# Attention with a residual on one core: loads of whole batches, and a new order of the first batches

## The chip, the cores and the metric

One core of a Trainium2 chip. The metric is the device time of one execution in microseconds (us), median of several executions.

## The reference

Attention in float32 over 32 batches of 512 x 512, with a bias that depends on the batch's stage, and a residual. Keys and values are the same array.

```python
bias = braak_embed[braak_stages][..., None]          # (32, 512, 1)
q = query + bias                                     # query = x
attn = jnp.einsum('bsd,btd->bst', q, key)            # key = value = f
attn = jax.nn.softmax(attn, axis=-1)
return x + jnp.einsum('bst,btd->bsd', attn, value)
```

## The kernel before

The work is cut into 128 tiles of 128 query rows, four to a batch. Every float32 product is made of three fp32r products of high and low parts (hi x hi, hi x lo, lo x hi), so a tile takes 12 matmuls for its scores and 12 for its values. ScalarE makes the high parts and the exponentials, VectorE the low parts of queries, keys and probabilities, the maximum, the 32 x 32 transposes and the result, and GpSimd adds the bias to the queries and makes the low parts of the values. SyncE issues every DMA: in each step the four moves of the probabilities of a tile between partitions, the store of an earlier tile, and one 256 KB tile each of queries, values, keys and residual, into rings of eight tiles. The engines run in steps of one tile, each with a fixed lead or lag in its own order, and wait for each other by semaphores. The first steps are written out by hand, in an order of their own on each engine.

Of the kernel before, what the change touches and what calls it, by code (L numbers as in the profile page):

```python
# [6 lines left out]
F32 = mybir.dt.float32  # L7
# [6 lines left out]
Q = 32  # L14
# [6 lines left out]

LOAD_K, LOAD_Q, LOAD_V, LOAD_X = 8, 6, 5, 2
# [6 lines left out]
def attention(nc, x, x_t, f, f_t, stage, embed, out):  # L29
    B, S, D = x.shape  # L30
# [4 lines left out]
    ROUNDS = (N - LOAD_K - FIRST) // UNROLL  # L35
# [4 lines left out]

    scratch = nc.dram_tensor("bias_rows", [B, S], F32).ap()
# [4 lines left out]
    q_sb = sb("q_sb", [P, 8, C, P])  # L46
    k_sb = sb("k_sb", [P, 8, S])
    v_sb = sb("v_sb", [P, 8, D])
    x_sb = sb("x_sb", [P, 8, D])
# [24 lines left out]
    onehot = sb("onehot", [STAGES, B])  # L74
# [23 lines left out]
    q_loaded = [sem(f"q_loaded{n}") for n in range(8)]  # L98
    k_loaded = [sem(f"k_loaded{n}") for n in range(8)]
    v_loaded = [sem(f"v_loaded{n}") for n in range(8)]  # L100
    x_loaded = [sem(f"x_loaded{n}") for n in range(8)]
# [32 lines left out]

    def run_steps(eng, step, first=0):

        for c in range(first, FIRST):
            step(0, c)
        with eng.Fori(0, ROUNDS) as m:
            for c in range(FIRST, FIRST + UNROLL):  # L140
                step(m, c)
        for c in range(FIRST, LAST + 1 - UNROLL * ROUNDS):
            step(ROUNDS, c)

    with nc.Block() as block:

        @block.sync
        def _(sp):
# [12 lines left out]
            def load_queries(m, c):  # L161
                if exists(m, c):
                    sp.dma_start(q_sb[:, c % 8, :, :], x_t[2 * m + c // C, c % C, :, :, :]  # L163
                                 ).then_inc(q_loaded[c % 8], 16)

            def load_keys(m, c):
                if exists(m, c):
                    sp.dma_start(k_sb[:, c % 8, :], f_t[2 * m + c // C, c % C, :, :]).then_inc(k_loaded[c % 8], 16)  # L168

            def load_values(m, c):  # L170
                if exists(m, c):
                    sp.dma_start(v_sb[:, c % 8, :], f[2 * m + c // C, P * (c % C):P * (c % C) + P, :]  # L172
                                 ).then_inc(v_loaded[c % 8], 16)

            def load_residual(m, c):
                if exists(m, c):
                    sp.dma_start(x_sb[:, c % 8, :], x[2 * m + c // C, P * (c % C):P * (c % C) + P, :]  # L177
                                 ).then_inc(x_loaded[c % 8], 16)

            def load_bias(m, b):  # L180
                if exists(m, C * b):
                    sp.dma_start(bias[:, b % 2, :, :],  # L182
                                 scratch[bass.ds(2 * m + b, 1), :].broadcast_to([P, S])
                                 ).then_inc(bias_loaded[b % 2], 16)

# [10 lines left out]

            def step(m, c):

                q_lo_before, v_lo_before = count(m, c + LOAD_Q - 7), count(m, c + LOAD_V - 7)
                k_lo_before, q_before = count(m, c + LOAD_K - 7), count(m, c - c % C + C - FIRST_Q)  # L200
                out_now = count(m, c - LAG_STORE + 1)
                pT_before, exp_now = count(m, c - 3), count(m, c + 1)


                if exists(m, c + LOAD_Q):
                    reach(qlo_done, q_lo_before)
                if exists(m, c + LOAD_V):
                    reach(vlo_done, v_lo_before)
                if exists(m, c + LOAD_K):
                    reach(klo_done, k_lo_before)  # L210
                if exists(m, c - LAG_STORE):
                    reach(out_done, out_now)

                if c % C == 1 and exists(m, c - 1 + 2 * C):
                    reach(q_ready, q_before)

                if exists(m, c):
                    reach(pT_done, pT_before)
                    reach(exp_done, exp_now)
                move_probabilities(m, c)  # L220
                store(m, c - LAG_STORE)
                load_queries(m, c + LOAD_Q)
                load_values(m, c + LOAD_V)
                load_keys(m, c + LOAD_K)
                load_residual(m, c + LOAD_X)
                if c % C == 1:
                    load_bias(m, c // C + 2)
# [4 lines left out]
            load_keys(0, 0)  # L232
            load_queries(0, 0)
            load_keys(0, 1)
            load_keys(0, 2)
            load_keys(0, 3)
            load_queries(0, 1)
            load_queries(0, 2)
            load_values(0, 0)
            load_values(0, 1)  # L240
            load_keys(0, 4)
            load_keys(0, 5)
            load_queries(0, 3)
            load_values(0, 2)
            sp.wait_ge(rows_ready, 1)
            sp.dma_start(scratch, rows_sb[:, :]).then_inc(rows_stored, 16)
            load_values(0, 3)
            sp.wait_ge(exp_done, 1)
            move_probabilities(0, 0)
            load_keys(0, 6)  # L250
            load_queries(0, 4)
            load_keys(0, 7)
            load_values(0, 4)
            load_queries(0, 5)
            sp.wait_ge(rows_stored, 16)
            sp.wait_ge(exp_done, 2)
            move_probabilities(0, 1)
            load_bias(0, 1)
            load_residual(0, 0)
            load_residual(0, 1)  # L260
            sp.wait_ge(klo_done, 2)
            sp.wait_ge(q_ready, C - FIRST_Q)
            for c in range(2):
                load_queries(0, c + LOAD_Q)
                load_values(0, c + LOAD_V)
                load_keys(0, c + LOAD_K)
                load_residual(0, c + LOAD_X)
            load_bias(0, 2)
# [5 lines left out]
        def _(pool):  # L274
# [3 lines left out]
            def add_bias(m, c):  # L278
                if not exists(m, c):
                    return  # L280
                if c % C == 0 or (isinstance(m, int) and UNROLL * m + c == FIRST_Q):
                    wait(pool, bias_loaded[c // C % 2], m, 16, 16 * (c // 8 + 1))
                wait(pool, q_loaded[c % 8], m, 16, 16 * (c // 8 + 1))
                rows = bias[:, c // C % 2, c % C, :].rearrange("p (n s) -> p n s", n=1).broadcast_to([P, C, P])
                pool.tensor_tensor(q_sb[:, c % 8, :, :], q_sb[:, c % 8, :, :], rows, ALU.add).then_inc(q_ready, 1)  # L285

            def low_values(m, c):
# [4 lines left out]
                pool.tensor_tensor(v_lo[:, half, n, :], v_sb[:, c % 8, :], v_hi[:, half, n, :].bitcast(F32),  # L292
                                   ALU.subtract).then_inc(vlo_done, 1)

            def step(m, c):
                add_bias(m, c + LEAD_BIAS)
                low_values(m, c + LEAD_V_LO)


            add_bias(0, FIRST_Q)  # L300
            low_values(0, 0)
            add_bias(0, 3)
            run_steps(pool, step)

        @block.scalar
        def _(act):
            def high_queries(m, c):
# [3 lines left out]
                if isinstance(m, int) and UNROLL * m + c < FIRST_Q:  # L311
                    wait(act, first_q_ready, 0, 0, c + 1)
                else:
                    wait(act, q_ready, m, 8, c + 1 - FIRST_Q)
                wait(act, scores_done, m, 8, c - 3)
                act.activation(q_hi[:, c % 4, :, :], q_sb[:, c % 8, :, :], ACT.Copy).then_inc(qhi_done, 1)

            def high_keys(m, c):
# [4 lines left out]
                wait(act, k_loaded[c % 8], m, 16, 16 * (c // 8 + 1))  # L323
                if n == 0:
                    wait(act, scores_done, m, 8, 4 * (b - 1))
                act.activation(k_hi[:, b % 2, n, :], k_sb[:, c % 8, :], ACT.Copy).then_inc(khi_done, 1)  # L326

            def high_values(m, c):
# [4 lines left out]
                wait(act, v_loaded[c % 8], m, 16, 16 * (c // 8 + 1))  # L333
                if n == 0:
                    wait(act, values_done, m, 8, 4 * (b - 1))
                act.activation(v_hi[:, b % 2, n, :], v_sb[:, c % 8, :], ACT.Copy).then_inc(vhi_done, 1)  # L336
# [17 lines left out]
            def step(m, c):  # L354
                exponentials(m, c)
                high_probabilities(m, c - LAG_PT)
                high_keys(m, c + LEAD_K_HI)
                high_queries(m, c + LEAD_Q_HI)
                high_values(m, c + LEAD_V_HI)

            high_keys(0, 0)
            high_keys(0, 1)
            high_queries(0, 0)
            high_keys(0, 2)

            act.wait_ge(bias_in_psum, 1)
            act.activation(bias[:, 0, :, :], ps_bias[:, :], ACT.Copy).then_inc(bias_loaded[0], 16)
            high_keys(0, 3)
            high_queries(0, 1)
            act.wait_ge(rows_in_psum, 1)  # L370
            act.activation(rows_sb[:, :], ps_rows[:B, :], ACT.Copy).then_inc(rows_ready, 1)
            high_values(0, 0)
            high_values(0, 1)
            high_queries(0, 2)
            high_keys(0, 4)
            high_keys(0, 5)
# [3 lines left out]
        def _(dve):  # L380
            def add_first_bias(c, rows):

                dve.wait_ge(q_loaded[c], 16)
                dve.tensor_tensor(q_sb[:, c, :, :], q_sb[:, c, :, :],
# [8 lines left out]
            def low_queries(m, c):  # L393
                if exists(m, c):
                    low(m, c, q_lo[:, c % 4, :, :], q_sb[:, c % 8, :, :], q_hi[:, c % 4, :, :], qlo_done, qhi_done)

            def low_keys(m, c):
                if exists(m, c):
                    half, n = c // C % 2, c % C
                    low(m, c, k_lo[:, half, n, :], k_sb[:, c % 8, :], k_hi[:, half, n, :], klo_done, khi_done)  # L400
# [31 lines left out]
            def result(m, c):  # L432
# [3 lines left out]
                wait(dve, x_loaded[c % 8], m, 16, 16 * (c // 8 + 1))  # L436
# [139 lines left out]
```

## Time and profile before

| | before |
|---|---|
| median of 3 runs | 751.1 us (749.59 to 753.68) |
| profiled execution | 750.92 us, span 749.0 us |
| TensorE busy with matmuls | 717.9 us (96%) |
| VectorE busy | 571.7 us (76%) |
| ScalarE, GpSimd busy | 376.5 us, 377.7 us (50% each) |
| DMA | 209.78 MB, mean 280 GB/s, 87.1% of 16 engines |
| granted TensorE clock | 0.986 of full speed |

The span is the stretch between the first and the last record of the profiled execution. Busy time is the time in which at least one instruction of an engine ran.

### The profile page before, as it was taken

Reading aid. Unit: us, or ns where it says so; the run is one execution under the profiler, and the core shown is the slowest. Engines: PE = TensorE matmul, PEld = TensorE weight load, DVE = VectorE, ACT = ScalarE, POOL = GpSimd, SP = SyncE. Lnnn points to the kernel's source line nnn. Section 1 sums busy time; section 2 is a strip of 40 time slices with the busy share of each in tenths; the row PEclk is TensorE's granted clock in tenths of the full one; section 3 lists DMA queues with packets and bytes.
Section 4 is the critical chain, followed back from the end, with each engine's and each line's share of the span. In section 5 each row is a group of like instructions: output and inputs, shape, how many; then the busy total and the mean of one; then the engine's idle time right before and its main releaser. Section 6 shows DMA issues by size and latency. Waiting matters only on the chain.

```text
span 749.0 us, 12641 instructions
## 1 busy us (share of the span) xinstructions
PE 717.9 (96%) x3085; PEld 581.7 (78%) x3085; DVE 571.7 (76%) x904; ACT 376.5 (50%) x771; POOL 377.7 (50%) x260
## 2 busy tenths in 40 slices
PE   8399999999999999999999999999999999999998
PEld 5278888888787887778787878787788788787786
DVE  5368778888778777887788778787778777778764
ACT  4445545454554554645555554554555454554541
POOL 3364445455456455555555555545546455545530
PEclk9689999999999999999999999999999999999999
DMA  6778899898999999999898888888999999988873
GB/s 214 262 225 285 297 282 295 283 298 284 295 291 286 294 288 293 292 297 292 277 305 289 290 297 282 292 291 294 291 293 298 275 305 288 293 285 288 276 231 112
DMA packets 170439, 209.78 MB, mean 280 GB/s; under 512 B 18962, under 2 KB 84498, under 8 KB 170424
## 3 DMA queue, kind: packets, MB, share of 16 engines
q1 hardware_dynamic: 170424, 209.61, 87.1%
q8 instruction: 6, 0.10, 0.1%
q14 instruction: 9, 0.07, 0.0%
HBM read 142.36 MB, written 33.62 MB: 235 GB/s over the span
## 4 chain that ended last, share of the span: by engine, by line
PE 37%; SPq 37%; issue 10%; DMA 6%; POOL 5%; ACT 3%; DVE 1%; POOLq 0%; ACTq 0%; DVEq 0%
SPq L189 20%; PE ps_o L490 19%; PE ps_s L490 18%; SPq L194 4%; SPq L172 3%; SPq L163 3%; POOL v_lo L292 3%; SPq L177 3%; SPq L168 3%; DMA k_sb<-in_fside_t 3%; POOL q_sb L285 2%; DMA q_sb<-in_x_t 2%; DMA pb_sb<-p_sb 1%; ACT p_sb L351 1%; SPq L182 1%
## 5 line engine op out<-in xcount | busy, mean ns | idle before, releaser
L285 POOL TENSOR_TENSOR q_sb<-q_sb,bias 128x512 f32<-128x512 f32 x126 | 167.8, 1332 | 331.7 <-DMA q_sb<-in_x_t 316.2
L292 POOL TENSOR_TENSOR v_lo<-v_sb,v_hi 128x512 fp32r<-128x512 f32 x128 | 214.2, 1674 | 16.7 <-ACT v_hi L336 16.6
L490 PE MATMUL ps_o<-v_lo,pT_hi 128*128 128x512 f32 x512 | 203.1, 397 | 14.5 <-POOL v_lo L292 14.2
L326 ACT ACTIVATE k_hi<-k_sb 128x512 fp32r<-128x512 f32 x128 | 80.7, 631 | 254.0 <-DMA k_sb<-in_fside_t 196.1
L490 PE MATMUL ps_o<-v_hi,pT_hi 128*128 128x512 f32 x512 | 200.8, 392 | 6.8 <-DVE pT_lo L391 6.5
L490 PE MATMUL ps_s<-k_hi,q_hi 128*128 128x512 f32 x512 | 201.0, 393 | 4.9 <-DVE q_lo L391 4.4
L490 PE MATMUL ps_s<-k_hi,q_lo 128*128 128x512 f32 x512 | 201.0, 393 | 0.0
L490 PE MATMUL ps_s<-k_lo,q_hi 128*128 128x512 f32 x512 | 200.8, 392 | 0.0
L490 PE MATMUL ps_o<-v_hi,pT_lo 128*128 128x512 f32 x512 | 200.3, 391 | 0.0
L429 DVE STREAM_TRANSPOSE ps_pT<-pb_sb 128x512 f32<-128x512 f32 x128 | 92.7, 724 | 74.3 <-DMA pb_sb<-p_sb 74.0
L391 DVE TENSOR_TENSOR q_lo<-q_sb,q_hi 128x512 fp32r<-128x512 f32 x128 | 143.6, 1122 | 0.2
L490 PEld LDWEIGHTS ps_o<-v_lo,pT_hi 128*128 128x128 f32 x512 | 96.6, 189 | 44.2 <-POOL v_lo L292 24.7
L413 DVE TENSOR_REDUCE negmax<-ps_s 128x1 f32<-128x512 f32 x128 | 87.9, 687 | 51.9 <-PE ps_s L490 50.9
L351 ACT ACTIVATE p_sb<-ps_s,negmax 128x512 f32<-128x512 f32 x128 | 86.5, 676 | 71.9 <-DVE negmax L413 71.7
L490 PEld LDWEIGHTS ps_o<-v_hi,pT_hi 128*128 128x128 f32 x512 | 96.6, 189 | 28.9 <-DVE pT_lo L391 8.5
L490 PEld LDWEIGHTS ps_s<-k_hi,q_hi 128*128 128x128 f32 x512 | 97.1, 190 | 26.9 <-DVE q_lo L391 5.2
L391 DVE TENSOR_TENSOR pT_lo<-ps_pT,pT_hi 128x512 fp32r<-128x512 f32 x128 | 88.5, 691 | 32.4 <-ACT pT_hi L344 24.4
L490 PEld LDWEIGHTS ps_s<-k_hi,q_lo 128*128 128x128 f32 x512 | 97.1, 190 | 20.5 <-DVE q_lo L391 0.4
L490 PEld LDWEIGHTS ps_s<-k_lo,q_hi 128*128 128x128 f32 x512 | 97.0, 189 | 20.3
L490 PEld LDWEIGHTS ps_o<-v_hi,pT_lo 128*128 128x128 f32 x512 | 96.6, 189 | 19.3
L391 DVE TENSOR_TENSOR k_lo<-k_sb,k_hi 128x512 fp32r<-128x512 f32 x128 | 92.1, 720 | 7.2 <-ACT k_hi L326 7.2
L440 DVE SCALAR_TENSOR_TENSOR o_sb<-ps_o,rowinv,x_sb 128x512 f32<-128x512 f32 x128 | 93.2, 728 | 5.4 <-PE ps_o L490 5.3
(28 smaller groups left out, 292.8 us busy)
## 6 DMA issues: line engine op xcount, KB each, us to landing
k_sb<-in_fside_t SPq DMA_DIRECT2D x128, 256.0 KB, 4.3
q_sb<-in_x_t SPq DMA_DIRECT2D x128, 256.0 KB, 2.9
v_sb<-in_fside SPq DMA_DIRECT2D x128, 256.0 KB, 3.3
pb_sb<-p_sb SPq DMA_DIRECT2D x512, 64.0 KB, 3.1
x_sb<-in_x SPq DMA_DIRECT2D x128, 256.0 KB, 4.7
out<-o_sb SPq DMA_DIRECT2D x128, 256.0 KB, 2.7
bias<-bias_rows SPq DMA_DIRECT2D x31, 256.0 KB, 4.8
bias_rows<-rows_sb SPq DMA_DIRECT2D x1, 64.0 KB, 2.9
```

Source lines behind the costliest of these rows:

```text
L163: sp.dma_start(q_sb[:, c % 8, :, :], x_t[2 * m + c // C, c % C, :, :, :]).then_inc(q_loaded[c % 8], 16)
L189: sp.dma_start(pb_sb[Q * a:Q * a + Q, c % 4, :, :], p_sb[:, c % 4, P * a:P * a + P]).then_inc(moved[c % 4], 16)
L194: sp.dma_start(out[2 * m + c // C, P * (c % C):P * (c % C) + P, :], o_sb[:, c % 4, :]).then_inc(stored[c % 4], 16)
L285: pool.tensor_tensor(q_sb[:, c % 8, :, :], q_sb[:, c % 8, :, :], rows, ALU.add).then_inc(q_ready, 1)
L292: pool.tensor_tensor(v_lo[:, half, n, :], v_sb[:, c % 8, :], v_hi[:, half, n, :].bitcast(F32), ALU.subtract).then_inc(vlo_done, 1)
L326: act.activation(k_hi[:, b % 2, n, :], k_sb[:, c % 8, :], ACT.Copy).then_inc(khi_done, 1)
L351: act.activation(p_sb[:, c % 4, :], ps_s[c % 4][:, :], ACT.Exp, bias=negmax[:, c % 4:c % 4 + 1], accum_out=rowsum[:, c % 4:c % 4 + 1]).the ...
L391: dve.tensor_tensor(dst, src, hi.bitcast(F32), ALU.subtract).then_inc(done, 1)
L413: dve.reduce_max(negmax[:, c % 4:c % 4 + 1], ps_s[c % 4][:, :], axis=AX.X, negate=True).then_inc(max_done, 1)
L429: dve.transpose(ps_pT[c % 2][:, :, :].rearrange("p c (j r) -> p r c j", r=C), pb_sb[:, c % 4, :, :].rearrange("p r (c u) -> p r c u", u=Q) ...
L440: dve.scalar_tensor_tensor(o_sb[:, c % 4, :], ps_o[c % 2][:, :], rowinv[:, c % 8:c % 8 + 1], x_sb[:, c % 8, :], ALU.mult, ALU.add).then_in ...
L490: last = pe.matmul(bank, lhs, rhs, start=(n == 0), stop=(n == len(terms) - 1))
```

## The change

The four rings of loads hold two whole batches each. A batch's keys, queries, values or residual come in one transfer of 1 MB whose rows are 8 KB per partition; the arrays in DRAM are laid out for it on the host. SyncE issues one such transfer in each step, behind the moves of a tile and ahead of the store: keys in phase 0 of a batch, residual and bias rows in phase 1, queries in phase 2, values in phase 3. The first batch's keys come in four transfers and its values in one, issued by ScalarE; its queries come in four from SyncE, with the second batch's keys right behind them. The product that makes the bias rows is split into high and low fp32r parts, with seven idle matmuls around it in place of nine ahead of it. GpSimd makes the low part of the values ahead of the bias add of the same step, and ScalarE makes the high parts of all four value tiles of the first batch ahead of the first exponential. Scores of the first tile of a batch wait for the low parts of its keys.

```diff
-    q_sb = sb("q_sb", [P, 8, C, P])
-    k_sb = sb("k_sb", [P, 8, S])
-    v_sb = sb("v_sb", [P, 8, D])
-    x_sb = sb("x_sb", [P, 8, D])
+    q_sb = sb("q_sb", [P, 2, C, C, P])
+    k_sb = sb("k_sb", [P, 2, C, S])
+    v_sb = sb("v_sb", [P, 2, C, D])
+    x_sb = sb("x_sb", [P, 2, C, D])
...
+    def load(eng, dst, src, b0, m, loaded):
+
+        eng.dma_start(dst, src[2 * m + b0, :, :, :]).then_inc(loaded, 16)
...
-            def load_queries(m, c):
-                if exists(m, c):
-                    sp.dma_start(q_sb[:, c % 8, :, :], x_t[2 * m + c // C, c % C, :, :, :]
-                                 ).then_inc(q_loaded[c % 8], 16)
-
-            def load_keys(m, c):
-                if exists(m, c):
-                    sp.dma_start(k_sb[:, c % 8, :], f_t[2 * m + c // C, c % C, :, :]).then_inc(k_loaded[c % 8], 16)
-
-            def load_values(m, c):
-                if exists(m, c):
-                    sp.dma_start(v_sb[:, c % 8, :], f[2 * m + c // C, P * (c % C):P * (c % C) + P, :]
-                                 ).then_inc(v_loaded[c % 8], 16)
-
-            def load_residual(m, c):
-                if exists(m, c):
-                    sp.dma_start(x_sb[:, c % 8, :], x[2 * m + c // C, P * (c % C):P * (c % C) + P, :]
-                                 ).then_inc(x_loaded[c % 8], 16)
-
-            def load_bias(m, b):
-                if exists(m, C * b):
-                    sp.dma_start(bias[:, b % 2, :, :],
-                                 scratch[bass.ds(2 * m + b, 1), :].broadcast_to([P, S])
-                                 ).then_inc(bias_loaded[b % 2], 16)
...
+            def load_batch(m, c):
+
+                b, phase = c // C, c % C
+                if phase == 0 and exists(m, c + 2 * C):
+                    load(sp, k_sb[:, b % 2, :, :], f_t, b + 2, m, k_loaded[b % 2])
+                if phase == 1 and exists(m, c):
+                    load(sp, x_sb[:, b % 2, :, :], x_p, b, m, x_loaded[b % 2])
+                if phase == 1 and exists(m, c + 2 * C):
+                    sp.dma_start(bias[:, b % 2, :, :], scratch[bass.ds(2 * m + b + 2, 1), :].broadcast_to([P, S])
+                                 ).then_inc(bias_loaded[b % 2], 16)
+                if phase == 2 and exists(m, c + 2 * C):
+                    load(sp, q_sb[:, b % 2, :, :, :].rearrange("p j n s -> p j (n s)"), x_t_rows, b + 2, m,
+                         q_loaded[b % 2])
+                if phase == 3 and exists(m, c + 2 * C):
+                    load(sp, v_sb[:, b % 2, :, :], f_p, b + 2, m, v_loaded[b % 2])
+
             def step(m, c):
 
-                q_lo_before, v_lo_before = count(m, c + LOAD_Q - 7), count(m, c + LOAD_V - 7)
-                k_lo_before, q_before = count(m, c + LOAD_K - 7), count(m, c - c % C + C - FIRST_Q)
-                out_now = count(m, c - LAG_STORE + 1)
-                pT_before, exp_now = count(m, c - 3), count(m, c + 1)
-
-
-                if exists(m, c + LOAD_Q):
+                phase = c % C
+                pT_before, exp_now, out_now = count(m, c - 3), count(m, c + 1), count(m, c - LAG_STORE + 1)
+                k_lo_before, q_before = count(m, c + C), count(m, c - 1 + C - FIRST_Q)
+                q_lo_before, v_lo_before = count(m, c + 2), count(m, c + 1)
+
+
+                if phase == 0 and exists(m, c + 2 * C):
+                    reach(klo_done, k_lo_before)
+                if phase == 1 and exists(m, c + 2 * C):
+                    reach(q_ready, q_before)
+                if phase == 2 and exists(m, c + 2 * C):
                     reach(qlo_done, q_lo_before)
-                if exists(m, c + LOAD_V):
+                if phase == 3 and exists(m, c + 2 * C):
                     reach(vlo_done, v_lo_before)
-                if exists(m, c + LOAD_K):
-                    reach(klo_done, k_lo_before)
                 if exists(m, c - LAG_STORE):
                     reach(out_done, out_now)
-
-                if c % C == 1 and exists(m, c - 1 + 2 * C):
-                    reach(q_ready, q_before)
 
                 if exists(m, c):
                     reach(pT_done, pT_before)
                     reach(exp_done, exp_now)
                 move_probabilities(m, c)
+                load_batch(m, c)
                 store(m, c - LAG_STORE)
-                load_queries(m, c + LOAD_Q)
-                load_values(m, c + LOAD_V)
-                load_keys(m, c + LOAD_K)
-                load_residual(m, c + LOAD_X)
-                if c % C == 1:
-                    load_bias(m, c // C + 2)
 
             sp.dma_start(stage_i[:, :], stage.rearrange("(n b) -> n b", n=1).broadcast_to([STAGES, B])
...
             sp.dma_start(embed_sb[:, :], embed).then_inc(embed_loaded, 16)
-            load_keys(0, 0)
-            load_queries(0, 0)
-            load_keys(0, 1)
-            load_keys(0, 2)
-            load_keys(0, 3)
-            load_queries(0, 1)
-            load_queries(0, 2)
-            load_values(0, 0)
-            load_values(0, 1)
-            load_keys(0, 4)
-            load_keys(0, 5)
-            load_queries(0, 3)
-            load_values(0, 2)
+            for j in range(C):
+                sp.dma_start(q_sb[:, 0, j, :, :], x_t[0, :, j, :, :]).then_inc(first_q_loaded[j], 16)
+            load(sp, k_sb[:, 1, :, :], f_t, 1, 0, k_loaded[1])
             sp.wait_ge(rows_ready, 1)
             sp.dma_start(scratch, rows_sb[:, :]).then_inc(rows_stored, 16)
-            load_values(0, 3)
             sp.wait_ge(exp_done, 1)
+            sp.wait_ge(klo_done, C)
             move_probabilities(0, 0)
-            load_keys(0, 6)
-            load_queries(0, 4)
-            load_keys(0, 7)
-            load_values(0, 4)
-            load_queries(0, 5)
+            load(sp, q_sb[:, 1, :, :, :].rearrange("p j n s -> p j (n s)"), x_t_rows, 1, 0, q_loaded[1])
             sp.wait_ge(rows_stored, 16)
+            sp.dma_start(bias[:, 1, :, :], scratch[1:2, :].broadcast_to([P, S])).then_inc(bias_loaded[1], 16)
             sp.wait_ge(exp_done, 2)
             move_probabilities(0, 1)
-            load_bias(0, 1)
-            load_residual(0, 0)
-            load_residual(0, 1)
-            sp.wait_ge(klo_done, 2)
+            load(sp, v_sb[:, 1, :, :], f_p, 1, 0, v_loaded[1])
+            load_batch(0, 0)
             sp.wait_ge(q_ready, C - FIRST_Q)
-            for c in range(2):
-                load_queries(0, c + LOAD_Q)
-                load_values(0, c + LOAD_V)
-                load_keys(0, c + LOAD_K)
-                load_residual(0, c + LOAD_X)
-            load_bias(0, 2)
+            load_batch(0, 1)
             run_steps(sp, step, first=2)
...
             def add_bias(m, c):
-                if not exists(m, c):
-                    return
-                if c % C == 0 or (isinstance(m, int) and UNROLL * m + c == FIRST_Q):
-                    wait(pool, bias_loaded[c // C % 2], m, 16, 16 * (c // 8 + 1))
-                wait(pool, q_loaded[c % 8], m, 16, 16 * (c // 8 + 1))
-                rows = bias[:, c // C % 2, c % C, :].rearrange("p (n s) -> p n s", n=1).broadcast_to([P, C, P])
-                pool.tensor_tensor(q_sb[:, c % 8, :, :], q_sb[:, c % 8, :, :], rows, ALU.add).then_inc(q_ready, 1)
+
+                if not exists(m, c):
+                    return
+                b, j = c // C, c % C
+                if is_start(m, c, C - 1):
+                    pool.wait_ge(bias_loaded[0], 16)
+                    pool.wait_ge(first_q_loaded[j], 16)
+                elif j == 0:
+                    wait(pool, bias_loaded[b % 2], m, 16, 16 * (b // 2 + 1))
+                    wait(pool, q_loaded[b % 2], m, 16, 16 * ((b + 1) // 2))
+                tile = q_sb[:, b % 2, j, :, :]
+                rows = bias[:, b % 2, j, :].rearrange("p (n s) -> p n s", n=1).broadcast_to([P, C, P])
+                pool.tensor_tensor(tile, tile, rows, ALU.add).then_inc(q_ready, 1)
 
             def low_values(m, c):
                 if not exists(m, c):
                     return
                 half, n = c // C % 2, c % C
                 wait(pool, vhi_done, m, 8, c + 1)
-                pool.tensor_tensor(v_lo[:, half, n, :], v_sb[:, c % 8, :], v_hi[:, half, n, :].bitcast(F32),
+                pool.tensor_tensor(v_lo[:, half, n, :], v_sb[:, half, n, :], v_hi[:, half, n, :].bitcast(F32),
                                    ALU.subtract).then_inc(vlo_done, 1)
 
             def step(m, c):
+                if not is_start(m, c + LEAD_V_LO, C - 1):
+                    low_values(m, c + LEAD_V_LO)
                 add_bias(m, c + LEAD_BIAS)
-                low_values(m, c + LEAD_V_LO)
-
-
-            add_bias(0, FIRST_Q)
+
+            add_bias(0, 2)
             low_values(0, 0)
             add_bias(0, 3)
+            for n in range(1, C):
+                low_values(0, n)
             run_steps(pool, step)
...
             def high_keys(m, c):
 
                 if not exists(m, c):
                     return
                 b, n = c // C, c % C
-                wait(act, k_loaded[c % 8], m, 16, 16 * (c // 8 + 1))
+                if is_start(m, c, C - 1):
+                    act.wait_ge(first_k_loaded[n], 16)
+                elif n == 0:
+                    wait(act, k_loaded[b % 2], m, 16, 16 * ((b + 1) // 2))
+                    wait(act, scores_done, m, 8, 4 * (b - 1))
+                act.activation(k_hi[:, b % 2, n, :], k_sb[:, b % 2, n, :], ACT.Copy).then_inc(khi_done, 1)
+
+            def high_values(m, c):
+
+                if not exists(m, c):
+                    return
+                b, n = c // C, c % C
                 if n == 0:
-                    wait(act, scores_done, m, 8, 4 * (b - 1))
-                act.activation(k_hi[:, b % 2, n, :], k_sb[:, c % 8, :], ACT.Copy).then_inc(khi_done, 1)
-
-            def high_values(m, c):
-
-                if not exists(m, c):
-                    return
-                b, n = c // C, c % C
-                wait(act, v_loaded[c % 8], m, 16, 16 * (c // 8 + 1))
-                if n == 0:
+                    wait(act, v_loaded[b % 2], m, 16, 16 * (b // 2 + 1))
                     wait(act, values_done, m, 8, 4 * (b - 1))
-                act.activation(v_hi[:, b % 2, n, :], v_sb[:, c % 8, :], ACT.Copy).then_inc(vhi_done, 1)
...
                 high_probabilities(m, c - LAG_PT)
-                high_keys(m, c + LEAD_K_HI)
+                if is_start(m, c, 1):
+                    if c == 1:
+                        for n in range(C, C + LEAD_K_HI - 2):
+                            high_keys(0, n)
+                else:
+                    high_keys(m, c + LEAD_K_HI)
                 high_queries(m, c + LEAD_Q_HI)
-                high_values(m, c + LEAD_V_HI)
-
+                if not is_start(m, c + LEAD_V_HI, C - 1):
+                    high_values(m, c + LEAD_V_HI)
+
+            for n in range(C):
+                act.dma_start(k_sb[:, 0, n, :], f_t[0, :, n, :]).then_inc(first_k_loaded[n], 16)
+            load(act, v_sb[:, 0, :, :], f_p, 0, 0, v_loaded[0])
+            act.wait_ge(embed_loaded, 16)
+            act.activation(embed_hi[:, :], embed_sb[:, :], ACT.Copy).then_inc(embed_hi_done, 1)
             high_keys(0, 0)
+            high_queries(0, 0)
             high_keys(0, 1)
-            high_queries(0, 0)
+
+
+            act.activation(bias[:, 0, :, :], ps_bias[:, :], ACT.Copy).then_inc(bias_loaded[0], 16)
             high_keys(0, 2)
-
-            act.wait_ge(bias_in_psum, 1)
-            act.activation(bias[:, 0, :, :], ps_bias[:, :], ACT.Copy).then_inc(bias_loaded[0], 16)
+            high_queries(0, 1)
             high_keys(0, 3)
-            high_queries(0, 1)
             act.wait_ge(rows_in_psum, 1)
             act.activation(rows_sb[:, :], ps_rows[:B, :], ACT.Copy).then_inc(rows_ready, 1)
-            high_values(0, 0)
-            high_values(0, 1)
             high_queries(0, 2)
-            high_keys(0, 4)
-            high_keys(0, 5)
+            for n in range(C):
+                high_values(0, n)
             run_steps(act, step)
...
                 low_probabilities(m, c - LAG_PT)
                 low_queries(m, c + LEAD_Q_LO)
                 inverse(m, c - LAG_SUM)
                 result(m, c - LAG_O)
+                if is_start(m, c, 1) and c == 1:
+                    for n in range(C, C + LEAD_K_LO - 2):
+                        low_keys(0, n)
...
-            low_keys(0, 0)
+            dve.wait_ge(embed_hi_done, 1)
+            dve.tensor_tensor(embed_lo[:, :], embed_sb[:, :], embed_hi[:, :].bitcast(F32), ALU.subtract
+                              ).then_inc(embed_lo_done, 1)
             dve.wait_ge(bias_in_psum, 1)
             add_first_bias(0, ps_bias[:, :P])
+            low_keys(0, 0)
+            low_queries(0, 0)
             low_keys(0, 1)
-            low_queries(0, 0)
-            low_keys(0, 2)
             dve.wait_ge(bias_loaded[0], 16)
             add_first_bias(1, bias[:, 0, 1, :])
+            low_keys(0, 2)
+            low_queries(0, 1)
             low_keys(0, 3)
-            low_queries(0, 1)
-            low_keys(0, 4)
             run_steps(dve, step)
...
                 if not very_first:
                     wait(pe, qlo_done, m, 8, c + 1)
+                    if c % C == 0:
+                        wait(pe, klo_done, m, 8, c + C)
                 wait(pe, exp_done, m, 8, c - 3)
...
+            def idle(times):
+                for _ in range(times):
+                    pe.matmul(ps_idle[:, :], idle_sb[:, :P].bitcast(F32R), idle_sb[:, :].bitcast(F32R),
+                              start=True, stop=True)
+
 
             pe.wait_ge(idle_ready, 1)
-            for _ in range(9):
-                pe.matmul(ps_idle[:, :], idle_sb[:, :P].bitcast(F32R), idle_sb[:, :].bitcast(F32R),
-                          start=True, stop=True)
-            pe.wait_ge(embed_loaded, 16)
-            pe.wait_ge(onehot_ready, 1)
-            pe.matmul(ps_bias[:, :], onehot[:, 0:1].broadcast_to([STAGES, P]), embed_sb[:, :], start=True, stop=True
-                      ).then_inc(bias_in_psum, 1)
-            pe.matmul(ps_rows[:B, :], onehot[:, :], embed_sb[:, :], start=True, stop=True
-                      ).then_inc(rows_in_psum, 1)
+            idle(5)
+            pe.wait_ge(embed_lo_done, 1)
+            columns = onehot[:, 0:1].broadcast_to([STAGES, P])
+            pe.matmul(ps_bias[:, :], columns, embed_hi[:, :], start=True, stop=False)
+            pe.matmul(ps_bias[:, :], columns, embed_lo[:, :], start=False, stop=True).then_inc(bias_in_psum, 1)
+            pe.matmul(ps_rows[:B, :], onehot[:, :], embed_hi[:, :], start=True, stop=False)
+            pe.matmul(ps_rows[:B, :], onehot[:, :], embed_lo[:, :], start=False, stop=True).then_inc(rows_in_psum, 1)
+            idle(2)
             run_steps(pe, step)
...
-    x_t = np.ascontiguousarray(x.reshape(B, C, P, C, P).transpose(0, 1, 4, 3, 2))
-    f_t = np.ascontiguousarray(f.reshape(B, C, C, Q, C, P).transpose(0, 4, 5, 2, 1, 3)).reshape(B, C, P, S)
-    arrays = {"in_x": x, "in_x_t": x_t, "in_fside": f, "in_fside_t": f_t,
+    x_t = np.ascontiguousarray(x.reshape(B, C, P, C, P).transpose(0, 4, 1, 3, 2))
+    f_t = np.ascontiguousarray(f.reshape(B, C, C, Q, C, P).transpose(0, 5, 4, 2, 1, 3)).reshape(B, P, C, S)
+    x_p = np.ascontiguousarray(x.reshape(B, C, P, D).transpose(0, 2, 1, 3))
+    f_p = np.ascontiguousarray(f.reshape(B, C, P, D).transpose(0, 2, 1, 3))
+    arrays = {"in_x": x_p, "in_x_t": x_t, "in_fside": f_p, "in_fside_t": f_t,
```

## Rows read from the trace of the kernel before

**Rows 1.** Stretches: busy us (x instructions), granted TensorE clock, DMA share, GB/s
```profile
30.00:50.00 20.00, 12.40 (x44) 9.70 (x44) 11.19 (x17) 9.50 (x20) 15.48 (x12) 0.74 0.81 267
...
100.00:200.00 100.00, 99.70 (x440) 82.21 (x439) 82.90 (x127) 52.47 (x109) 53.76 (x36) 1.00 0.90 289
...
725.00:749.00 24.00, 20.34 (x87) 15.70 (x85) 13.70 (x22) 4.14 (x9) 1.29 (x1) 1.00 0.39 135
```

**Rows 2.** Waits between 100 us and 700 us: total us, times, longest us
```profile
POOL q_sb L285 <- DMA q_sb<-in_x_t: 282.7, 107, 4.5
...
PE ps_o L490 <- POOL v_lo L292: 10.4, 17, 1.3
```

**Rows 3.** Timeline of the start: start us, us, engine, line, operation, idle before
```profile
20.83 0.63 ACT L326 ACTIVATE k_hi<-k_sb 128x512 fp32r<-128x512 f32 x1 [5.61 <-DMA k_sb<-in_fside_t]
...
22.84 0.79 PE L490 MATMUL ps_s<-k_hi,q_hi 128*128 128x512 f32 x1 [3.63 <-DVE q_lo L391]
...
30.50 1.26 POOL L285 TENSOR_TENSOR q_sb<-q_sb,bias 128x512 f32<-128x512 f32 x1 [15.55 <-DMA bias<-bias_rows]
```

More of the change, by code:

```diff
@@ L20 @@
 LAG_SUM, LAG_PT, LAG_O, LAG_STORE = 1, 2, 3, 4
-LOAD_K, LOAD_Q, LOAD_V, LOAD_X = 8, 6, 5, 2
 UNROLL = 8
@@ L26, with attention @@
 FIRST_Q = 2
-def attention(nc, x, x_t, f, f_t, stage, embed, out):
-    B, S, D = x.shape
+def attention(nc, x_p, x_t, f_p, f_t, stage, embed, out):
+    B, S, D = out.shape
     C = S // P
@@ L34, in attention @@
     assert S == D == C * P and C == 4 and N % UNROLL == 0
-    ROUNDS = (N - LOAD_K - FIRST) // UNROLL
+    ROUNDS = (N - UNROLL - FIRST) // UNROLL
     LAST = N - 1 + LAG_STORE
+    x_t_rows = x_t.rearrange("b p j n s -> b p j (n s)")
     scratch = nc.dram_tensor("bias_rows", [B, S], F32).ap()
@@ L73, in attention @@
     wrap = sb("wrap", [STAGES, B])
-    onehot = sb("onehot", [STAGES, B])
+    onehot = sb("onehot", [STAGES, B], F32R)
+    embed_hi = sb("embed_hi", [STAGES, S], F32R)
+    embed_lo = sb("embed_lo", [STAGES, S], F32R)
     own_i = sb("own_i", [STAGES, 1], I32)
@@ L97, in attention @@
     bias_loaded = [sem(f"bias_loaded{n}") for n in range(2)]
[L98 to L101, printed above, removed]
+    first_k_loaded = [sem(f"first_k_loaded{n}") for n in range(C)]
+    first_q_loaded = [sem(f"first_q_loaded{n}") for n in range(C)]
+    k_loaded = [sem(f"k_loaded{n}") for n in range(2)]
+    q_loaded = [sem(f"q_loaded{n}") for n in range(2)]
+    v_loaded = [sem(f"v_loaded{n}") for n in range(2)]
+    x_loaded = [sem(f"x_loaded{n}") for n in range(2)]
+    embed_hi_done = sem("embed_hi_done")
+    embed_lo_done = sem("embed_lo_done")
     first_q_ready = sem("first_q_ready")
@@ L133, in exists, with is_start @@
         return 0 <= UNROLL * m + c < N if isinstance(m, int) else True
+    def is_start(m, c, last):
+        return isinstance(m, int) and UNROLL * m + c <= last
+    def load(eng, dst, src, b0, m, loaded):
+        eng.dma_start(dst, src[2 * m + b0, :, :, :]).then_inc(loaded, 16)
     def run_steps(eng, step, first=0):
@@ L310, in high_queries @@
                     return
-                if isinstance(m, int) and UNROLL * m + c < FIRST_Q:
+                if is_start(m, c, FIRST_Q - 1):
                     wait(act, first_q_ready, 0, 0, c + 1)
@@ L315, in high_queries @@
                 wait(act, scores_done, m, 8, c - 3)
-                act.activation(q_hi[:, c % 4, :, :], q_sb[:, c % 8, :, :], ACT.Copy).then_inc(qhi_done, 1)
+                act.activation(q_hi[:, c % 4, :, :], q_sb[:, c // C % 2, c % C, :, :], ACT.Copy).then_inc(qhi_done, 1)
             def high_keys(m, c):
@@ L332, in high_values @@
                 b, n = c // C, c % C
-                wait(act, v_loaded[c % 8], m, 16, 16 * (c // 8 + 1))
                 if n == 0:
+                    wait(act, v_loaded[b % 2], m, 16, 16 * (b // 2 + 1))
                     wait(act, values_done, m, 8, 4 * (b - 1))
-                act.activation(v_hi[:, b % 2, n, :], v_sb[:, c % 8, :], ACT.Copy).then_inc(vhi_done, 1)
+                act.activation(v_hi[:, b % 2, n, :], v_sb[:, b % 2, n, :], ACT.Copy).then_inc(vhi_done, 1)
             def high_probabilities(m, c):
@@ L381, in add_first_bias @@
             def add_first_bias(c, rows):
-                dve.wait_ge(q_loaded[c], 16)
-                dve.tensor_tensor(q_sb[:, c, :, :], q_sb[:, c, :, :],
+                dve.wait_ge(first_q_loaded[c], 16)
+                dve.tensor_tensor(q_sb[:, 0, c, :, :], q_sb[:, 0, c, :, :],
                                   rows.rearrange("p (n s) -> p n s", n=1).broadcast_to([P, C, P]), ALU.add
@@ L394, in low_queries @@
                 if exists(m, c):
-                    low(m, c, q_lo[:, c % 4, :, :], q_sb[:, c % 8, :, :], q_hi[:, c % 4, :, :], qlo_done, qhi_done)
+                    low(m, c, q_lo[:, c % 4, :, :], q_sb[:, c // C % 2, c % C, :, :], q_hi[:, c % 4, :, :], qlo_done, qhi_done)
             def low_keys(m, c):
@@ L399, in low_keys @@
                     half, n = c // C % 2, c % C
-                    low(m, c, k_lo[:, half, n, :], k_sb[:, c % 8, :], k_hi[:, half, n, :], klo_done, khi_done)
+                    low(m, c, k_lo[:, half, n, :], k_sb[:, half, n, :], k_hi[:, half, n, :], klo_done, khi_done)
             def low_probabilities(m, c):
@@ L435, in result @@
                     return
-                wait(dve, x_loaded[c % 8], m, 16, 16 * (c // 8 + 1))
+                if c % C == 0:
+                    wait(dve, x_loaded[c // C % 2], m, 16, 16 * (c // 8 + 1))
                 wait(dve, stored[c % 4], m, 32, 16 * (c // 4))
@@ L440, in result @@
                 dve.scalar_tensor_tensor(o_sb[:, c % 4, :], ps_o[c % 2][:, :], rowinv[:, c % 8:c % 8 + 1],
-                                         x_sb[:, c % 8, :], ALU.mult, ALU.add).then_inc(out_done, 1)
+                                         x_sb[:, c // C % 2, c % C, :], ALU.mult, ALU.add).then_inc(out_done, 1)
             def step(m, c):
@@ L445, in step @@
                 transpose_probabilities(m, c - LAG_PT)
-                low_keys(m, c + LEAD_K_LO)
+                if not is_start(m, c, 1):
+                    low_keys(m, c + LEAD_K_LO)
                 low_probabilities(m, c - LAG_PT)
@@ L511, in scores @@
                     wait(pe, qlo_done, m, 8, c + 1)
+                    if c % C == 0:
+                        wait(pe, klo_done, m, 8, c + C)
                 wait(pe, exp_done, m, 8, c - 3)
```

## The prediction, made before the changed kernel ran

> What bounds the kernel is TensorE. Each of the 128 tiles takes 24 matmuls, 3,072 in all, and an undisturbed stretch runs 440 of them in 99.7 us [rows 1], 0.227 us each, which makes 697 us of the 749 us span. The other 52 us are lost in three places. Between 50 us and 700 us some 15 us go (what 24 matmuls a tile leave of them); 10.4 us are waits of value matmuls for v_lo of GpSimd [rows 2], which comes late because the bias add ahead of it in the same step waits for one query tile (282.7 us of such waits) [rows 2]. The last 24 us hold 20 us of work, so 4 us go there [rows 1]. The rest, about 30 us, goes before 50 us: 30 us to 50 us holds 44 matmuls, 10 us of work [rows 1], and scores of the fourth tile wait until 22.84 us because k_hi waited for a key tile issued behind the first moves; bias rows land only at 30.5 us [rows 3].
>
> The change puts v_lo ahead of the bias add and cuts SyncE's issues from nine per tile to six, with the same bytes. Each load has two to three steps of 5.4 us to land, and needs about 1 MB / 289 GB/s = 3.6 us [rows 1], so the late v_lo should go: minus 12 us of the 15. At the start the keys of the second batch come early, which takes away the 4 us hole before the fourth scores, but v_hi of four tiles now stands ahead of the first exponential, and queries, bias, values and keys follow in 1 MB pieces that the next moves queue behind. I expect 30 us to shrink to about 20: minus 10 us. The end stays. Sum: 751 - 12 - 10 = 729 us.
>
> The strongest way to the other side: moves of probabilities stand behind a 1 MB transfer in the queue in every tile, pT comes 0.2 us late per tile, 25 us in 128 tiles, which eats both gains and gives 755 us.
>
> I predict 729 us, range 717 to 743; faster 0.88, same 0.06, slower 0.06.

## The result, and the profile after

The changed kernel takes 723.16 us (median of 4 runs, 722.11 to 723.62), the kernel before 751.91 us beside it: ratio 0.9617, 95% interval 0.9587 to 0.9648, 3.8% faster. The span of the profiled execution went from 749.0 us to 721.4 us. What each matmul costs is unchanged: both kernels run 3,072 of them at 0.227 us, 697 us, so the loss around them fell from 52 us to about 24 us.

The stretches of the kernel after, with the columns of [rows 1] (busy us and instructions of PE, PEld, DVE, ACT and POOL, granted clock, DMA share, GB/s):

```profile
25.00:30.00 5.00, 1.27 (x3) 1.08 (x4) 2.01 (x5) 1.78 (x4) 3.59 (x3) 0.74 1.02 415
30.00:50.00 20.00, 20.00 (x80) 16.31 (x80) 13.98 (x24) 11.31 (x24) 10.83 (x8) 0.89 0.95 312
...
100.00:200.00 100.00, 100.00 (x443) 82.81 (x442) 77.56 (x130) 52.33 (x111) 51.58 (x39) 1.00 0.99 301
...
697.40:721.40 24.00, 20.35 (x87) 15.71 (x85) 13.71 (x22) 4.17 (x9) 1.29 (x1) 0.98 0.45 153
```

The stretch from 30 us to 50 us holds 80 matmuls where it held 44, and the last 24 us hold the same 20.35 us of TensorE as before. The middle has no gap at all. This is the whole of 50 us to 700 us, first in the kernel before, then in the one after:

```profile
50.00:700.00 650.00, 639.37 (x2793) 522.20 (x2792) 514.31 (x812) 338.44 (x695) 342.45 (x231) 1.00 0.91 290
```

```profile
50.00:700.00 650.00, 650.00 (x2869) 538.21 (x2868) 502.28 (x834) 336.76 (x712) 320.58 (x237) 1.00 0.97 295
```

That is 76 more matmuls in 650 us, 17 us of work at 0.227 us each.

The waits of TensorE after the change, over the whole span (total us, times, longest us):

```profile
PE ps_o L494 <- DVE pT_lo L388: 6.2, 1, 6.2
PE ps_o L557 <- DVE embed_lo L472: 2.1, 1, 2.1
PE ps_s L549 <- POOL idle_sb L254: 1.5, 1, 1.5
```

No wait for v_lo is left (10.4 us in 17 waits in [rows 2]); the only long wait is a single one at the start.

What changed most is on the engine that has no row of busy time, SyncE. Its waits in the kernel before, between 50 us and 700 us:

```profile
SPq L189 <- DVE q_lo L391: 0.7, 2, 0.5
SPq L159 <- ACT p_sb L351: 0.6, 1, 0.6
```

and in the kernel after, over the same stretch (its two largest):

```profile
SPq L172 <- ACT p_sb L339: 90.9, 90, 2.4
SPq L177 <- DVE k_lo L388: 8.1, 23, 0.4
```

Before, SyncE waited 1.3 us in 650 us: it went from one issue to the next without a rest. After, it waits for the exponential in 90 of some 119 tiles, as a queue that is ahead of its work should. The page before also shows SyncE's queue with as large a share as TensorE of the chain of work that ended last:

```profile
PE 37%; SPq 37%; issue 10%; DMA 6%; POOL 5%; ACT 3%; DVE 1%; POOLq 0%; ACTq 0%; DVEq 0%
```

The timeline of its queue shows one step of each, first before (start us, us from first to last issue of the merged group):

```profile
409.01 2.50 SPq L189 DMA_DIRECT2D pb_sb<-p_sb  x4
411.71 0.43 SPq L194 DMA_DIRECT2D out<-o_sb  x1
412.33 0.34 SPq L163 DMA_DIRECT2D q_sb<-in_x_t  x1
412.76 0.40 SPq L172 DMA_DIRECT2D v_sb<-in_fside  x1
413.36 0.33 SPq L168 DMA_DIRECT2D k_sb<-in_fside_t  x1
413.88 0.33 SPq L177 DMA_DIRECT2D x_sb<-in_x  x1
414.45 2.53 SPq L189 DMA_DIRECT2D pb_sb<-p_sb  x4
```

then after:

```profile
408.88 4.40 SPq L177 DMA_DIRECT2D pb_sb<-p_sb  x4
413.48 0.62 SPq L146 DMA_DIRECT2D k_sb<-in_fside_t  x1
414.20 0.49 SPq L182 DMA_DIRECT2D out<-o_sb  x1
414.86 3.11 SPq L177 DMA_DIRECT2D pb_sb<-p_sb  x4
```

A step before is nine issues that fill it from end to end; every fourth step has the bias rows as a tenth. Taken from store to store over 200 us to 600 us, the step of SyncE was 5.63 us before and 5.45 us after, and TensorE needs 24 x 0.227 = 5.44 us.

The start, in the kernel after, answers to [rows 3]:

```profile
24.88 3.71 POOL L269 TENSOR_TENSOR q_sb<-q_sb,bias 128x512 f32<-128x512 f32 x3 [3.56 <-DMA bias<-bias_rows]
26.17 0.63 ACT L302 ACTIVATE q_hi<-q_sb 128x512 fp32r<-128x512 f32 x1 [5.44 <-POOL q_sb L269]
...
28.73 0.79 PE L494 MATMUL ps_o<-v_hi,pT_hi 128*128 128x512 f32 x1 [6.15 <-DVE pT_lo L388]
...
34.02 0.51 PE L494 MATMUL ps_s<-k_hi,q_hi 128*128 128x512 f32 x1
```

The bias add of the fifth tile starts at 24.88 us in place of 30.50 us. The scores of the fifth tile start at 34.02 us. In the kernel before they start at 42.94 us, with the same 60 product matmuls done ahead of them:

```profile
42.94 0.40 PE L490 MATMUL ps_s<-k_hi,q_hi 128*128 128x512 f32 x1
```

So 8.9 us of the 27.6 us of span were gained at the start. The end is alike, and the other 18.7 us were gained in the steady part.

### The profile page after: what moved, and what is told of

Its sections match the earlier page's. It is cut to its first block, busy times and chain, and to the rows that moved or that the text cites. A ratio compares the mean times of both kernels' runs of the same rounds, so it can differ in the third digit from the quotient of the medians.

```text
span 721.4 us, 11591 instructions
## 1 busy us (share of the span) xinstructions
PE 708.0 (98%) x3083; PEld 582.3 (81%) x3083; DVE 545.9 (76%) x905; ACT 366.8 (51%) x772; POOL 345.4 (48%) x260
## 4 chain that ended last, share of the span: by engine, by line
PE 95%; DMA 2%; ACT 1%; SPq 1%; DVE 1%; POOL 0%; issue 0%; DVEq 0%; POOLq 0%
PE ps_o L494 48%; PE ps_s L494 47%; DMA q_sb<-in_x_t 1%; DMA bias<-bias_rows 1%; POOL q_sb L269 0%; SPq L177 0%; ACT v_hi L324 0%; DVE pT_lo L388 0%; ACT p_sb L339 0%; ACT pT_hi L332 0%; DVE o_sb L438 0%; SPq L231 0%; DVE ps_pT L426 0%; DVE negmax L410 0%; ACT q_hi L302 0%
## 5 line engine op out<-in xcount | busy, mean ns | idle before, releaser
L276 POOL TENSOR_TENSOR v_lo<-v_sb,v_hi 128x512 fp32r<-128x512 f32 x128 | 181.4, 1418 | 265.7 <-ACT v_hi L324 262.9
L494 PE MATMUL ps_o<-v_lo,pT_hi 128*128 128x512 f32 x512 | 200.2, 391 | 0.0
L388 DVE TENSOR_TENSOR q_lo<-q_sb,q_hi 128x512 fp32r<-128x512 f32 x128 | 122.9, 960 | 0.2
L388 DVE TENSOR_TENSOR k_lo<-k_sb,k_hi 128x512 fp32r<-128x512 f32 x128 | 93.8, 734 | 1.6 <-ACT k_hi L314 1.6
```

The lines of the kernel that those rows point to most:

```text
L276: pool.tensor_tensor(v_lo[:, half, n, :], v_sb[:, half, n, :], v_hi[:, half, n, :].bitcast(F32), ALU.subtract).then_inc(vlo_done, 1)
L388: dve.tensor_tensor(dst, src, hi.bitcast(F32), ALU.subtract).then_inc(done, 1)
L494: last = pe.matmul(bank, lhs, rhs, start=(n == 0), stop=(n == len(terms) - 1))
```

## The experiments

Two theories stood for the steady part. By the one of the forecast, v_lo came late because GpSimd did it behind a bias add that waited for queries. By its rival, which the forecast did not have, SyncE could not issue nine to ten DMAs in the 5.44 us that TensorE needs for a tile, and v_lo was only the place where that lateness showed. A third, the row size of the loads, had to be told apart as well.

**The order of GpSimd alone, in the kernel before**

```diff
             def step(m, c):
-                add_bias(m, c + LEAD_BIAS)
                 low_values(m, c + LEAD_V_LO)
+                add_bias(m, c + LEAD_BIAS)
```

Expected: 

> The kernel before, with one edit: in the steps of GpSimd the low part of the values stands ahead of the bias add. Theory of the forecast (the late v_lo comes from its place behind a bias add that waits for queries): the middle loss of about 19 us goes, 732 to 737 us. Rival (SyncE has no idle time in its steps of 5.6 us, so everything is late by its issue rate, and v_lo is only where it shows): the same time, 748 to 753 us, with the lateness showing as another wait.

Measured: 748.50 us against 753.01 us, ratio 0.994 (0.9913 to 0.9967). The step of SyncE stayed 5.62 us. TensorE's waits between 50 us and 700 us:

```profile
PE ps_o L490 <- DVE pT_lo L391: 6.4, 17, 0.8
```

No wait for v_lo is left, 17 waits for pT_lo stand in its place, and the time moved by 4.5 us where the theory of the order wanted 16 us or more. The time lies at the low edge of what the rival said; the lateness did move to another wait. The steady part hardly moved: 2,795 matmuls between 50 us and 700 us, where the kernel before ran 2,793. Where the 4.5 us come from was not followed up; the scores of the fifth tile start 0.8 us earlier.

**The residual loads issued by ScalarE, in the kernel before**

```diff
-                load_residual(m, c + LOAD_X)
...
                 high_values(m, c + LEAD_V_HI)
+                load_residual(m, c + LOAD_X)
...
+            def load_residual(m, c):
+                if exists(m, c):
+                    wait(act, out_done, m, 8, c - 7)
+                    act.dma_start(x_sb[:, c % 8, :], x[2 * m + c // C, P * (c % C):P * (c % C) + P, :]
+                                  ).then_inc(x_loaded[c % 8], 16)
```

The line taken out stands in the step of SyncE, the one put in at the end of the step of ScalarE. SyncE's residual loads of the first two steps go to ScalarE as well.

Expected: 

> The kernel before, with the 256 KB loads of the residual issued by ScalarE in place of SyncE, at the end of its step; rows, bytes and the order of GpSimd stay. Theory of SyncE's issue rate: its step falls by about 0.5 us, from 5.6 us to about 5.1 us, under the 5.44 us of TensorE, waits of SyncE for the exponential appear, and the middle loss goes: 731 to 738 us. Theory of GpSimd's order: 748 us or more, as the bias add still stands first. Theory of the row size (2 KB rows move too slowly in the DMA engines): 748 us or more, as the rows stay.

Measured: 733.41 us, ratio 0.9744 (0.9717 to 0.9772), 19.6 us less than the kernel before beside it. Its stretch from 50 us to 700 us, and below it the waits of SyncE there:

```profile
50.00:700.00 650.00, 650.00 (x2870) 538.21 (x2869) 497.37 (x837) 338.24 (x716) 330.54 (x238) 1.00 0.93 299
```

```profile
SPq L159 <- ACT p_sb L349: 31.5, 40, 1.7
SPq L189 <- DVE q_lo L396: 0.9, 2, 0.6
```

TensorE has no gap, with the same 2 KB rows, the same bytes and the bias add still ahead of v_lo; GpSimd still waited 211.9 us for queries between 100 us and 700 us. One issue of nine taken off SyncE gave the whole gain of the steady part: the span went from 749.0 us to 732.5 us though the scores of the fifth tile started 2.4 us later, at 45.32 us, which makes 18.9 us.

The edit also sends the residual through a queue of ScalarE, and a second queue could have helped by itself. Three figures speak against it. A move took SyncE 0.62 us to issue, its pause included, with the residual in its queue and without. In the kernel before, transfers landed 2.7 us to 4.8 us after their issue (medians by kind), so they did not pile up. And the changed kernel sends 207.5 MB of its 209.8 MB through SyncE's queue and has no gap. This settles the main cause.

**Four issues for each load, in the changed kernel, by partitions and by tiles**

```diff
-        eng.dma_start(dst, src[2 * m + b0, :, :, :]).then_inc(loaded, 16)
+        for a in range(C):
+            eng.dma_start(dst[Q * a:Q * a + Q, :, :], src[2 * m + b0, Q * a:Q * a + Q, :, :]).then_inc(loaded, 16)
...
+        for j in range(C):
+            eng.dma_start(dst[:, j, :], src[2 * m + b0, :, j, :]).then_inc(loaded, 16)
```

The first cut is by partitions, with rows of 8 KB; the second, in a kernel of its own, is by tiles, with rows of 2 KB. The waits for a load count to 64 in place of 16.

Expected, by partitions: 

> The changed kernel, with each 1 MB load issued as four of 256 KB, each for 32 partitions with its rows of 8 KB: nine issues per tile again, with long rows. Theory of SyncE's issue rate: the step of SyncE is back at 5.5 us or more, and the middle loses 10 to 20 us: 733 to 745 us. Theory of the row size, and that of GpSimd's order: 721 to 725 us.

Expected, by tiles: 

> The changed kernel, with each 1 MB load issued as four of 256 KB, one for each tile, with rows of 2 KB: nine issues per tile and short rows. Theory of SyncE's issue rate: as with four issues of long rows, 733 to 745 us. Theory of the row size: 735 to 745 us here, and about 723 us with the four issues of long rows. Theory of GpSimd's order: 721 to 725 us.

Measured: 769.21 us, 773.23 us, 787.75 us and 802.58 us in four executions by partitions, and 764.96 us by tiles (763.11 to 767.52; ratio to the kernel before 1.0173, 1.0138 to 1.0207). Both are far slower than the changed kernel's 723.16 us, as the issue rate says in direction, but by more than it said in size. For the split by tiles two steps of SyncE's queue read:

```profile
436.86 2.78 SPq L178 DMA_DIRECT2D pb_sb<-p_sb  x4
439.84 1.98 SPq L147 DMA_DIRECT2D k_sb<-in_fside_t  x4
441.92 0.38 SPq L183 DMA_DIRECT2D out<-o_sb  x1
442.47 2.98 SPq L178 DMA_DIRECT2D pb_sb<-p_sb  x4
```

Four loads take 1.98 us to issue where one of 1 MB took 0.62 us, and the step was 5.77 us from 200 us to 600 us, with 2.8 us of waits of SyncE between 50 us and 700 us. In that stretch TensorE ran 2,720 matmuls where the changed kernel ran 2,869: 149 x 0.227 = 34 us. The scores of the fifth tile start at 39.28 us, 5.3 us later. Together that is 39 us of the 41.8 us measured; the rest lies behind 700 us. The estimate of 733 to 745 us had taken a step of 5.5 us to 5.6 us for one of 5.77 us; each move took 0.67 us to issue here, pause included, and 0.62 us in the kernel before. With the split by partitions the DMA engines read as busy at 1.05 for 289 GB/s from 200 us to 600 us, and SyncE, with a step of 5.71 us, waited 30.0 us between 50 us and 700 us, 23.7 us of it for exponentials. So a second limit is mixed in, and that kernel says nothing clean on the issue rate alone.

**The second batch's keys late, in the changed kernel**

```diff
-            load(sp, k_sb[:, 1, :, :], f_t, 1, 0, k_loaded[1])
             sp.wait_ge(rows_ready, 1)
...
             move_probabilities(0, 0)
+            load(sp, k_sb[:, 1, :, :], f_t, 1, 0, k_loaded[1])
             load(sp, q_sb[:, 1, :, :, :].rearrange("p j n s -> p j (n s)"), x_t_rows, 1, 0, q_loaded[1])
```

Expected: 

> The changed kernel, with one edit at the start: the keys of the second batch (1 MB) are issued behind the moves of the first tile and ahead of the second batch's queries, in place of right at the start. Theory that the start was shortened by loads issued ahead of the moves (keys first, and with them the bias rows): ScalarE waits in its second step for these keys, queries and bias rows of the second batch come 3 to 4 us later, and the values of the first tile start at about 32 us in place of 28.7 us: 725 to 728 us. Rival (the start was shortened by something else, the order of ScalarE and GpSimd in the first batch): 722 to 724 us.

Measured: 726.02 us, 2.9 us above the changed kernel. The ratios to the kernel before are 0.9647 (0.9624 to 0.9669) and 0.9617 (0.9587 to 0.9648); these intervals overlap, so it is the traces that carry the reading:

```profile
28.30 3.70 POOL L269 TENSOR_TENSOR q_sb<-q_sb,bias 128x512 f32<-128x512 f32 x3 [7.36 <-DMA bias<-bias_rows]
...
32.16 0.79 PE L494 MATMUL ps_o<-v_hi,pT_hi 128*128 128x512 f32 x1 [9.51 <-DVE pT_lo L388]
```

The values of the first tile start at 32.16 us in place of 28.73 us, because the bias rows stand behind one more 1 MB transfer, and the scores of the fifth tile at 36.80 us in place of 34.02 us, 2.8 us.

**The bias rows of the second batch early, in the kernel before**

```diff
             load_queries(0, 4)
+            sp.wait_ge(rows_stored, 16)
+            load_bias(0, 1)
             load_keys(0, 7)
             load_values(0, 4)
             load_queries(0, 5)
-            sp.wait_ge(rows_stored, 16)
             sp.wait_ge(exp_done, 2)
             move_probabilities(0, 1)
-            load_bias(0, 1)
```

Expected: 

> The kernel before, with one edit at the start: the bias rows of the second batch are loaded two transfers behind the moves of the first tile in place of behind those of the second (issued at about 19 us in place of 25.8 us). Theory that these rows set the hole ahead of the values of the first tile: that hole shrinks by 4 to 6 us, 745 to 749 us. Rival (the hole has another cause, and another wait takes its place): 751 to 753 us.

Measured: 748.08 us against 753.11 us, ratio 0.9936 (0.9909 to 0.9963). Its timeline:

```profile
23.97 1.28 POOL L285 TENSOR_TENSOR q_sb<-q_sb,bias 128x512 f32<-128x512 f32 x1 [8.57 <-DMA bias<-bias_rows]
...
28.50 0.49 PE L490 MATMUL ps_o<-v_hi,pT_hi 128*128 128x512 f32 x1 [0.76 <-DVE pT_lo L391]
...
34.48 0.79 PE L490 MATMUL ps_o<-v_lo,pT_hi 128*128 128x512 f32 x1 [5.49 <-POOL v_lo L292]
```

The hole ahead of the values went from 6.5 us to 0.8 us, but part was given back one matmul later, in a wait for v_lo of 5.5 us (2.7 us before). The scores of the fifth tile start at 39.34 us, 3.6 us earlier.

## Why the prediction was right in its sum and wrong in one cause

The main cause of the result is SyncE's issue rate: the engine that issues the DMAs needed longer for a tile than TensorE did. Before the change SyncE issued nine DMAs a tile, and ten in every fourth, in 5.63 us, with 1.3 us of waits in 650 us, while TensorE needs 5.44 us a tile. SyncE set the pace of the steady part. With six issues and the bias rows it waits for the exponentials instead, and TensorE runs 650 us without a gap. With nothing changed in the kernel before but one of the nine issues, the residual load, given to ScalarE, it took 733.4 us against 753.0 us beside it, and TensorE again had no gap in 650 us. The changed kernel took 723.2 us; what it gained beyond that lies at the start, where its fifth tile's scores begin 11.3 us earlier than in that run. The Trainium skill, in "DMA: Bandwidth & Descriptors", section "Issuing engines are not separate DMA queues", says that issuing from several engines saves only the time the sequencer spends on initiating a DMA, "which is usually small relative to the DMA itself". The run agrees: with the same rows and bytes it saved issue time. One issue was small beside its DMA here too, about 0.36 us for a residual load that landed after 4.7 us; but nine to ten such issues stand one behind the other in each tile, and taking one away was worth 19.6 us.

The number came out inside the range, with two terms off in opposite ways: 12 us for a steady part that gave 18.7 us, 10 us for a start that gave 8.9 us. That the first term was won at all is in part luck: the forecast explained the loss by the order of GpSimd and named the fewer issues without a price, and it was they that brought the gain.

- **TensorE bounds the kernel, 697 us of matmuls, 52 us lost around them.** Right. The loss is about 24 us after, and each matmul is still 0.227 us from the next.
- **The steady part loses 15 us, because v_lo on GpSimd stands behind a bias add that waits for one query tile.** This is the step that failed. The rows were read rightly: those waits were there. But the engine that released the wait was not the one that was short of time. With v_lo put ahead of the bias add in the kernel before, and nothing else, the waits for v_lo went to zero, 6.4 us of waits for pT_lo appeared, and the time fell from 753.0 us to 748.5 us only, with 2,795 matmuls in 650 us in place of 2,793. In the run with the residual load moved off SyncE the bias add still stood first, and no wait of TensorE was left in 650 us. The queries came late because they were issued late. The forecast had the nine and six issues as a fact of the change, and did not hold them against the 5.44 us of a tile; SyncE's waits, 1.3 us in 650 us, were in the trace to be read, and the share of its queue in the chain that ended last, 37%, stood on the page of the profile.
- **That gives back 12 us.** The term was too small. The steady part gave 18.7 us: 27.6 us of span less 8.9 us at the start, with the ends alike. The listed waits of TensorE counted 10.4 us, and the forecast put the whole loss of the stretch at some 15 us, of which 3 us were to stay. Nothing stayed: the stretch ran 76 more matmuls in 650 us, 17 us, and the loss went on at that rate behind 700 us.
- **Each 1 MB load lands in time.** Right, though not in 3.6 us: it took 8.6 us to 9.1 us (medians) from issue to landing, in one queue with moves and stores. Each load has two to three steps of 5.44 us.
- **The start shrinks by 10 us, by early keys of the second batch.** Right in size, 8.9 us, and the 3.6 us hole ahead of the fourth tile's scores is gone. The keys are one part of two. With the second batch's keys issued behind the first moves, the changed kernel took 726.0 us in place of 723.2 us, and its fifth tile's scores started 2.8 us later. With the second batch's bias rows loaded at 19.5 us in place of 25.8 us, the kernel before took 748.1 us in place of 753.1 us. Both act through one chain: bias rows, bias add of the fifth tile, its high part on ScalarE, and behind that in ScalarE's order the high part of the first probabilities, which the first values need. The changed kernel still has a hole of 6.2 us ahead of the first values.
- **The end stays.** Right: 20.35 us of TensorE in the last 24 us, against 20.34 us.
- **The other side: moves behind a 1 MB transfer make pT late in every tile.** It did not happen, though half of it is real. Moves land in 5.2 us in place of 3.1 us, but VectorE's wait for them between 100 us and 700 us fell from 72.7 us to 2.5 us, because they are issued as soon as the exponential is done. The transpose comes two steps after the exponential, which leaves room for 2 us more.

What is not settled: the changed kernel with each 1 MB load cut in four of 2 KB rows took 765.0 us, more than the issue count alone explains against the kernel before, which issues as many. Its step was 5.77 us against 5.63 us; each move took 0.67 us to issue in place of 0.62 us. What does that is open. With the loads cut in four by partitions, the same burst, moves landed later still (6.7 us against 4.4 us), yet took 0.63 us to issue, so neither the burst nor a late landing explains it by itself. The split of the 8.9 us at the start among the other reorderings (ScalarE's own issues, the order of value parts) was not tried, nor where the 4.5 us come from that v_lo ahead of the bias add gave the kernel before.

## What to carry to other kernels

Add up the issue times of the engine that issues the DMAs in one step, and hold them against the step of the busiest engine. An issuing queue that waits for nothing over hundreds of microseconds can be the bottleneck, even when no engine shows a wait for it; giving one of its issues to an idle engine tests that. Here the cure was fewer, larger transfers or a second issuing engine, and to reorder the engine that TensorE waited for moved the wait to another name.

At the start of such a pipeline, follow the first long hole of TensorE back through the in-order engines to the DMA that ends it, and issue that one ahead of the large loads.

## What the runs showed of the hardware

- What an issue on SyncE costs goes little by its bytes: with each load of the changed kernel cut in four, four issues of 256 KB took 1.98 us, 0.5 us each; uncut, one of 1 MB took 0.62 us.
- The same issue does not always take the same time: from 200 us to 600 us the 64 KB moves took 0.62 us each, pause included, in the kernel before and 0.75 us in the changed one, in one step 4.40 us for four. It costs nothing here, as SyncE has time to spare. The reason is not shown: with the 1 MB loads cut by partitions, moves took 0.63 us each to issue though they landed after 6.7 us in place of 5.2 us.
- Rows of 8 KB did not lower the busy share of the DMA engines: 0.97 at 295 GB/s from 50 us to 700 us, against 0.91 at 290 GB/s with 2 KB rows. Cut by 32 partitions, the same long rows gave 1.05 at 289 GB/s from 200 us to 600 us and the slowest kernel of all, 769.2 us in its fastest execution.
- After the hole of 6.2 us at the start, TensorE's matmuls came 0.43 us apart for 12 matmuls and then 0.23 us apart, and the granted clock reads 0.50 from 28.7 us to 34.0 us, the lower of its two levels (1.2 and 2.4 GHz). The first 12 value matmuls took 5.3 us in place of 2.7 us for it.
